# First tile by halves of its weights, part of x fetched two steps later, five squares ahead of a wait

**Profiler page.** The page is one execution under the profiler, slowest core; times in us unless marked ns, Lnnn a source line. Parts: engine busy times, 40 slices in busy tenths (PEclk is TensorE's granted clock), DMA queues, the critical chain, the costliest instruction groups (busy, mean ns, idle before and its releaser), DMA issues. The chain is left out here.

```text
span 284.2 us, 3216 instructions
## 1 busy us (share of the span) xinstructions
PE 277.5 (98%) x1219; PEld 226.0 (80%) x1219; DVE 196.2 (69%) x195; ACT 153.8 (54%) x172; POOL 16.0 (6%) x22
## 2 busy tenths in 40 slices
PE   6999999999999999999999999999999999999996
PEld 2788888788888888888888877688888888888885
DVE  2665449999987687985941579989979984523232
ACT  3346543454454447667763999685694655453000
POOL 0000000000000000000220612700000000000000
PEclk9999999999999999999999999999999999999999
DMA  6999996523244899579799699999600000000223
GB/s 197 376 371 372 371 360 207 187 75 125 98 149 150 265 288 291 177 211 366 202 275 217 125 197 195 182 202 205 228 1 0 2 0 0 2 0 0 110 77 111
DMA packets 35487, 49.50 MB, mean 174 GB/s; under 512 B 2320, under 2 KB 25104, under 8 KB 35472
## 3 DMA queue, kind: packets, MB, share of 16 engines
q1 hardware_dynamic: 32448, 39.34, 42.1%
q0 software_dynamic: 2592, 9.44, 17.6%
q10 hardware_dynamic: 432, 0.52, 0.7%
HBM read 37.75 MB, written 2.10 MB: 140 GB/s over the span
## 5 line engine op out<-in xcount | busy, mean ns | idle before, releaser
L373 PE MATMUL psum<-mov_hi,sta_hi 128*128 128x512 f32 x224 | 85.7, 391 | 1.5 <-ACT sta_hi L621 0.8
L373 PE MATMUL psum<-mov_hi,sta_lo 128*128 128x512 f32 x224 | 85.2, 390 | 0.0
L373 PE MATMUL psum<-mov_lo,sta_hi 128*128 128x512 f32 x224 | 85.1, 389 | 0.0
L373 PEld LDWEIGHTS psum<-mov_hi,sta_hi 128*128 128x128 f32 x224 | 41.8, 188 | 12.3 <-ACT sta_hi L621 1.3
L373 PEld LDWEIGHTS psum<-mov_hi,sta_lo 128*128 128x128 f32 x224 | 42.0, 188 | 9.0 <-DVE sta_lo L801 0.4
L373 PEld LDWEIGHTS psum<-mov_lo,sta_hi 128*128 128x128 f32 x224 | 42.0, 188 | 8.7
L373 PE MATMUL psum<-qm_hi,qs_hi 128*128 128x512 f32 x112 | 43.9, 392 | 1.2 <-DVE qm_lo L767 1.2
L373 PE MATMUL psum<-qm_hi,qs_lo 128*128 128x512 f32 x112 | 43.6, 389 | 0.0
L373 PE MATMUL psum<-qm_lo,qs_hi 128*128 128x512 f32 x112 | 43.6, 389 | 0.0
L511 ACT CAST sta_hi<-w_raw 128x1024 fp32r<-128x1024 f32 x19 | 20.0, 1053 | 38.2 <-PE psum L373 23.9
L733 DVE TENSOR_TENSOR sta_lo<-w_raw,sta_hi 128x1024 fp32r<-128x1024 f32 x19 | 23.2, 1223 | 19.5 <-ACT sta_hi L511 19.5
(11 more groups left out here) (71 smaller groups left out, 328.7 us busy)
## 6 DMA issues: line engine op xcount, KB each, us to landing
x<-xT SPq DMA_DIRECT2D x23, 512.0 KB, 8.6
w_raw<-emb SPq DMA_DIRECT2D x35, 256.0 KB, 3.7
w_raw<-linT SPq DMA_DIRECT2D x35, 256.0 KB, 4.8
f<-emb SPq DMA_DIRECT2D x8, 512.0 KB, 6.4
x<-x POOLq DMA_DIRECT2D x8, 512.0 KB, 7.1
sig<-x POOLq DMA_DIRECT2D x4, 512.0 KB, 8.9
x<-sig POOLq DMA_DIRECT2D x4, 512.0 KB, 7.9
outT<-lin SPq DMA_DIRECT2D x7, 256.0 KB, 2.0
```

The source lines that it names most:

```text
L373: return nc.tensor.matmul(psum[:, bank, :], sta[:, st, d * P:(d + 1) * P], mov[:, mt, :], start=start, stop=stop, skip_group_check=skip)
```

**Timings so far.**

- median of 3 runs: 286.04 us (285.85 to 286.26)
- the profiled execution: its time: 285.97 us
- the profiled execution: its span: 284.2 us
- TensorE busy: 277.5 us (98% of the span)
- VectorE busy: 196.2 us (69%)
- ScalarE busy: 153.8 us (54%)
- granted TensorE clock, mean: 1.00

**Computes.**

```python
sum_emb = sae_features @ emb
sum_sq = sae_features * sae_features @ (emb * emb)
interaction = 0.5 * (sum_emb * sum_emb - sum_sq)
h = jax.nn.relu(interaction @ mlp1_w.T + mlp1_b)
interaction_out = h @ mlp2_w.T + mlp2_b
linear_out = sae_features @ linear_w.T + linear_b
return linear_out + interaction_out
```

**Patch.** Three things are changed. In step 0 TensorE takes its first tile by halves of the weights, two column blocks at a time with all three products of each, and VectorE makes the rests in an order that follows it, the first weight tile's rest in two halves. The eight pieces of x's quarters A21 and A22 are fetched at steps 4 to 10 in place of 2 to 9. ScalarE's squares are placed anew around the first wait of the squares' stage: A12's third and fourth piece go to steps 25 and 26, and after step 27 stand both halves of f11, A22's first and second piece and A11's fourth. The squares that stood among the first five steps of the squares' stage become fewer by that.

```diff
--- before.py
+++ after.py
@@ -249,7 +249,7 @@
                 if n >= RING + 1:
                     sp.wait_ge(w_lo_ready, n - RING)
                 elif n == RING:
-                    sp.wait_ge(w0_lo_ready, 2)
+                    sp.wait_ge(w0_lo_ready, 3)
                 i, j = divmod(n, STEPS)
                 for op, (kh, nh) in enumerate(W_BLOCKS[i]):
                     k = kh * 8 + 2 * j
@@ -287,8 +287,11 @@
                 if n == 1:
                     sp.dma_start(b_sb[:], bias).then_inc(b_loaded, 16)
 
-                if 2 <= n < 2 + 2 * STEPS:
-                    load_x((A21, A22)[n % 2], (n - 2) // 2)
+                if 4 <= n < 10:
+                    load_x((A21, A22)[n % 2], (n - 4) // 2)
+                if n == 10:
+                    load_x(A21, 3)
+                    load_x(A22, 3)
 
                 if 19 <= n < 19 + STEPS:
                     load_again(A12, n - 19, r12_loaded)
@@ -384,17 +387,28 @@
 
 
             SET = BANK_SET[PB] * DT
-            for t in range(2):
-                pe.wait_ge(x0_hi_ready, t + 1)
-                for d in range(DT):
-                    pe.wait_ge(w0_hi_ready, 3 if t else 1 + d // 2)
-                    product(SET + d, sta_hi[0], t, d, mov_hi[0], t, start=t == 0)
-                pe.wait_ge(w0_lo_ready, t + 1)
-                for d in range(DT):
-                    product(SET + d, sta_lo[0], t, d, mov_hi[0], t)
-                pe.wait_ge(x0_lo_ready, t + 1)
-                for d in range(DT):
-                    mm = product(SET + d, sta_hi[0], t, d, mov_lo[0], t)
+
+            pe.wait_ge(x0_hi_ready, 1)
+            for half in range(2):
+                pe.wait_ge(w0_hi_ready, half + 1)
+                for d in (2 * half, 2 * half + 1):
+                    product(SET + d, sta_hi[0], 0, d, mov_hi[0], 0, start=True)
+                pe.wait_ge(x0_lo_ready, 1)
+                for d in (2 * half, 2 * half + 1):
+                    product(SET + d, sta_hi[0], 0, d, mov_lo[0], 0)
+                pe.wait_ge(w0_lo_ready, half + 1)
+                for d in (2 * half, 2 * half + 1):
+                    product(SET + d, sta_lo[0], 0, d, mov_hi[0], 0)
+            pe.wait_ge(x0_hi_ready, 2)
+            pe.wait_ge(w0_hi_ready, 3)
+            for d in range(DT):
+                product(SET + d, sta_hi[0], 1, d, mov_hi[0], 1)
+            pe.wait_ge(w0_lo_ready, 3)
+            for d in range(DT):
+                product(SET + d, sta_lo[0], 1, d, mov_hi[0], 1)
+            pe.wait_ge(x0_lo_ready, 2)
+            for d in range(DT):
+                mm = product(SET + d, sta_hi[0], 1, d, mov_lo[0], 1)
             mm.then_inc(step_done, 1)
 
 
@@ -636,30 +650,28 @@
                     begin_z1(2 * (n - 20) + 1)
                 if 22 <= n < 26:
                     square_x(A21, n - 22)
-                if n in (23, 24):
+                if 23 <= n < 27:
                     square_x(A12, n - 23)
                 if 25 <= n:
                     square_x(A11, n - 25)
-                if n in (26, 27):
-                    square_f(f11, 0, n - 26)
+                if n == 27:
+                    square_f(f11, 0, 0)
+                    square_f(f11, 0, 1)
+                    square_x(A22, 0)
+                    square_x(A11, 3)
+                    square_x(A22, 1)
             for m in range(Q_STEPS):
-                if m == 0:
-                    square_x(A22, 0)
                 q_leading(m)
                 if m == 0:
-                    square_x(A22, 1)
-                    square_x(A11, 3)
-                if m == 1:
                     square_f(f21, 2, 0)
                     square_x(A22, 2)
+                if m == 1:
+                    square_f(f12, 1, 0)
                 if m == 2:
-                    square_f(f12, 1, 0)
                     square_x(A22, 3)
                 if m == 3:
-                    square_x(A12, 2)
                     square_f(f22, 3, 0)
                 if m == 4:
-                    square_x(A12, 3)
                     square_f(f21, 2, 1)
                 if m == 5:
                     square_f(f12, 1, 1)
@@ -794,15 +806,27 @@
 
             nc.vector.memset(zeros[:], 0.0).then_inc(zeros_ready, 1)
 
-            for t in range(2):
+            def first_x_hi(t):
                 dve.wait_ge(x0_loaded[t], 16)
                 nc.vector.tensor_copy(mov_hi[0][:, t, :], x[:, A12 * 8 + t, :]).then_inc(x0_hi_ready, 1)
-                dve.wait_ge(w0_hi_ready, 2 + t)
-                nc.vector.tensor_tensor(sta_lo[0][:, t, :], w_raw[0][:, t, :], sta_hi[0][:, t, :].bitcast(F32),
-                                        ALU.subtract).then_inc(w0_lo_ready, 1)
+
+            def first_x_lo(t):
                 dve.wait_ge(x0_hi_ready, t + 1)
                 nc.vector.tensor_tensor(mov_lo[0][:, t, :], x[:, A12 * 8 + t, :], mov_hi[0][:, t, :].bitcast(F32),
                                         ALU.subtract).then_inc(x0_lo_ready, 1)
+
+            def first_w_lo(n, t, c0, c1):
+                dve.wait_ge(w0_hi_ready, n)
+                nc.vector.tensor_tensor(sta_lo[0][:, t, c0:c1], w_raw[0][:, t, c0:c1],
+                                        sta_hi[0][:, t, c0:c1].bitcast(F32), ALU.subtract).then_inc(w0_lo_ready, 1)
+
+            first_x_hi(0)
+            first_x_lo(0)
+            first_w_lo(1, 0, 0, NH)
+            first_w_lo(2, 0, NH, NB)
+            first_x_hi(1)
+            first_w_lo(3, 1, 0, NB)
+            first_x_lo(1)
 
 
             dve.wait_ge(x_loaded[A12][1], 16)
```

**Outcome.** Run time went down by 1.2%.

The kernel takes 282.60 us (282.54 to 283.05, five runs) in place of 286.04 us (285.79 to 286.67): a ratio of 0.9881, 95% interval 0.9866 to 0.9896, or 3.4 us less. The forecast was 284.0 us with a range of 283.1 to 285.2 us: the right side, but too small a gain. The profiled execution took 282.86 us over a span of 281.1 us, 3.1 us less than the span before.

A forecast was written before the change was run, and what follows sets the result against it. The prediction took TensorE to bound the kernel, so only its waits could be won: 286.04 us less 1.8 us in the squares' stage and 0.2 us at the start gives 284.0 us, range 283.1 to 285.2 us.

The forecast's parts named there:

- the prediction's count of the places where TensorE loses time: Whole kernel: TensorE waits in two places, the start and the squares' stage; nothing behind holds it before the end.
- the start: Steps 0 and 1: step 0 by halves ends about 1.2 us sooner, of which 0.1 to 0.3 us remains.
- the squares' stage: Steps m = 0 to 8: 96 matmuls take 23.7 us, should take 21.9; all or nearly all of 1.8 us returns.
- the later fetch of x: Pieces of x put off two steps (11 us): no gain counted, only a risk of landing late for VectorE's additions.
- the 2.0 us of the sum: Whole kernel: 1.8 us from the squares' stage and 0.2 us from the start, off 286.04 us.
- the way to the other side: Late pieces of x hold VectorE's additions; TensorE waits 3 us, ending at about 287.0 us; slower had chance 0.04.
- hardly holds step 1 up: Start: step 1 begins at 11.60 us because its weights land at 10.46 and their cast ends at 11.51 us.
- they would land as before: Start: step 1's weights, issued ahead of the put-off pieces of x, still land at 10.46 us.

**Why the prediction was right on the side and short on the size.**

The main cause of the gain is the squares' new place in ScalarE's program: with the squares alone put back into the changed kernel it takes 284.75 us in place of 282.60 us, so 2.15 of the 3.44 us are theirs. The remaining 1.29 us (1.18 us against the executions of the kernel before that ran beside it) come from the first tile and the later x together.

The step that failed is the prediction's count of the places where TensorE loses time. It named two, the start and the squares' stage, and put the later fetch of x at nothing, as a risk only. The traces show a third place between them: TensorE takes 142.16 us from the first matmul of step 2 to that of the squares' stage in the kernel before and 141.50 us after the change, and this 0.66 us belongs to the later x, for the stretch takes 142.16 to 142.51 us in the three traced kernels with x as before and 141.44 to 141.57 us in the four with the later x. Of the 1.11 us by which the gain in the traces (3.11 us) exceeds the 2.0 us of the sum, the 0.66 us are the largest part; the start gave 0.22 us more than its 0.2 us, and the squares 0.23 us more than their 1.8 us. Another 0.33 us of the 3.44 us is in no trace: the profiled execution of the kernel before lies 0.07 us below its median, that of the changed one 0.26 us above.

- **The squares' stage: right, and nearly in size.** The prediction took 1.8 us from the spacing of the stage's first 96 matmuls rather than from the waits shown (0.69 + 0.54 us), named ScalarE's casts as late because squares stood between them, and saw room for four squares ahead of the stage. The traces give 2.03 us from the stage's start to the MLP (the matrix products that close the kernel): 1.92 us in those 96 matmuls and 0.11 us behind them. The prediction took 21.9 us as the time without waits, from a stretch that itself begins with a wait; after the change they take 21.77 us. With the squares put back the cast for the stage's fifth step (m = 4) starts 2.3 us later, and the waits of 0.70 and 0.55 us return, although the stage starts as early.

- **The later x: put at nothing, and worth about 0.65 us.** The prediction made it the way to the other side, by pieces of x that come too late for VectorE. No such wait came. What it did was to let the weights of the first stage's step 8 land 2.7 us sooner, since two pieces of x (1 MB) are no longer fetched ahead of them. Moving 1 MB takes 2.8 us at the 371 GB/s that the kernel before moves from 7 to 39 us, an estimate that fits. The Trainium skill, "DMA: Bandwidth & Descriptors", section "Queues, rings and completion order", says that each DMA engine takes the descriptors of a ring in order. The traces agree: VectorE's addition that waits for these weights starts at 36.76 to 36.95 us in four kernels with the later x and at 39.42 to 39.58 us in three without. Part of that is indirect: the weights of the steps ahead come sooner too, free a ring buffer sooner, and so step 8's load is issued 3.0 us sooner. The trace of the kernel before had the loss: a wait of 0.34 us at 55.86 us, 0.67 us by the spacing of matmuls around 44 and 55 us. It stands in TensorE's list of waits at 0.3 us, and the prediction passed it over. With ten warm-up matmuls (products of zeros ahead of the first data) in place of seven on both sides, the later x is worth 0.65 us (285.76 against 285.11 us).

- **The start: a term sized from one draw.** The prediction said that step 0, the one with the first tile, hardly holds step 1 up, since step 1's weights land at 10.46 us, that they would land as before, and gave the first tile 0.1 to 0.3 us. Step 1 started 0.41 us sooner, and its weights landed 0.38 us sooner. That landing is a draw: in six other traces of kernels with and without each part it lay between 9.71 and 10.19 us, so the size of the term in any one pair of traces is in part luck. With the old tile TensorE is not through with step 0 before 11.60 to 11.65 us even where the weights come at 9.80 or 10.19 us, so there step 0 did hold step 1 up. With the new tile step 1 starts 1.1 us after the landing, at 10.82 to 11.19 us. In the trace of the kernel before both ends were 0.1 us apart, and a tie in one trace does not say which end binds in the next.

- **The parts are not a sum.** Alone, the first tile saved 0.2% and the later x nothing (ratio 1.0008); together 0.5%. There are two reasons. A sooner start alone runs into the wait for step 8's weights: step 1 came 0.78 us sooner, but only 0.44 us were left at the start of the squares' stage. And the kernel with the later x alone was profiled with TensorE at its lower level, 1.2 GHz (0.43 us from matmul to matmul, 0.23 us at the higher), up to 9.6 us; step 1 started at 13.14 us. Raising the seven warm-up matmuls to ten brought that kernel from 286.58 to 285.11 us and step 1 to 11.63 us, with the higher level from about 7 us on, so the loss is shown. That it is the rate rests on the spacing in these two traces; at most 0.2 us of the 1.51 us is the second half of the weights, which came that much later in the slower one. In the three traces with the new first tile TensorE does not wait between its parts, and in that of the change it is at 0.23 us for a matmul from 6.15 us on.

- **What stays open.** The kernel before was profiled at the higher level. Its untraced executions lie in two groups, 285.3 to 286.1 and 286.3 to 287.0 us; with ten warm-ups none is above 286.16 us, and with the new first tile none above 286.13 us. That the upper group is the lower level at the start is likely, but no trace of one was taken. Of the kernel with the later x alone ten of twelve executions took 286.3 us or more, where nine of 24 of the kernel before beside it did; why is not shown. How the 1.29 us of the first tile and x divide between fewer such starts, the sooner step 1 and the two gaps at 44 and 55 us is therefore not settled; the traces of the kernels before and after give 1.08 us for the last two (0.42 + 0.66).

**What to carry to other kernels.**

Where two conditions end within 0.1 us of each other in a trace, work out the gain of moving one of them both ways, with either as the one that binds, and look at every wait of the engine that bounds the kernel, the ones of 0.3 us too: shown idle time is less than what the spacing of matmuls says was lost (here 0.34 us of 0.67, and 1.23 of 1.9). A load that is not needed yet costs what stands behind it in its queue, not only its own bandwidth. And work of an engine that runs strictly in order belongs ahead of the wait that it would otherwise stand behind, if its data are there.

**What the runs showed of the hardware.**

After seven warm-up matmuls (1.19 to about 4.35 us) and an idle time of 0.2 to 0.5 us, TensorE began the first tile at either level: its first two matmuls took 0.70 us in the profile of the kernel before and 1.19 us in that of the changed one. The page's granted clock reads 1.00 in both. The clock record in the traces tells them apart: its first entry, for the full clock, begins at 4.2 us in the kernel before, at 5.7 to 6.0 us in the three with the new first tile and at 9.8 us in the one with the later x alone, and the page counts the time before it as full. The spacing of matmuls, 0.43 or 0.23 us for 512 columns, agrees with it. The 9.8 us came with waits of 0.5 and 0.4 us in the first tile; that these waits kept the lower level is not shown, since the kernel before has such waits too and was at the higher level. The Trainium skill, "TensorE: Matmul & The Clock Gate", section "What's actually happening", says that the count of slow matmuls varies from run to run of the same kernel. No kernel was traced twice here; the kernel before and that with the later x alone, whose TensorE program is the same, had none and nine slow matmuls in the first tile. After ten warm-ups (full clock from 5.4 and 4.7 us) both traces had the matmuls of the first tile's third group at 0.23 us but for the first of them, and so the tile's later ones.
